# Interaction tower: a reordered prologue, eight half units for the last four steps, and first layers ahead of the gathered rows

## The diff under test

The loads of the small tables' ids go to ScalarE's DMA queue and the first two broadcast reads of the ids are issued there; the feature loads come behind them. The first features are turned after nine one-hot tiles. The dense features are split into their three bf16 parts once, in 96 rows of 512 columns, written to DRAM and read back eight times, where before VectorE and ScalarE made the parts on all rows of 3072 columns. The transposes of unit 0 stand before the last lookups, and its spreads wait for the copy of their part of `oh_t` alone. The units are four of 256 rows and eight of 128. In each unit both first layers of the unit before come ahead of the transposes, and the transposed rows are copied behind the first layers' copies. In the last unit the spreads and products come ahead of the second and third layers of the unit before.

The diff, with unchanged lines and the views of the new dense buffers left out:

```diff
@@ -63,6 +63,11 @@
 DENSE_PARTS = [(0, 0), (0, 1), (0, 2), (1, 0), (2, 0), (2, 1), (1, 1), (1, 2)]
 LOW = slice(4 * D, 6 * D)
+LOW_2 = slice(4 * D, 5 * D)
+DB = 512
+DENSE_BLOCKS, WEIGHT_BLOCKS = B // DB, N1 // DB
+DROWS = (DENSE_BLOCKS + WEIGHT_BLOCKS) * D
 DW = B + 2 * N1
 C_ID, C_SE, C_BD, C_ROW = 0, P, 4 * P, 4 * P + K
@@ -82,15 +87,19 @@
-X1_AFTER = 12
+X0_AFTER, X1_AFTER = 8, 42
+DENSE_LEFT_AFTER, DENSE_LOW_AFTER = 28, 33
 X_AHEAD = 3
 XB = 32
 X_BLOCKS, X_GROUPS = FPAD * H // XB, P // XB
 ALPHA_AFTER, C_AFTER = LAST_OF_PAIR[0], LAST_OF_PAIR[1]
-WHOLE = 5
+FIRST_E_AFTER = NCH - 4
+WHOLE = 4
 UNITS = [(s, 0, W) for s in range(WHOLE)] + [(s, at, P) for s in range(WHOLE, STEPS) for at in (0, P)]
 LAST = len(UNITS) - 1
 LAST_UNIT_OF = [max(u for u, unit in enumerate(UNITS) if unit[0] == s) for s in range(STEPS)]
@@ -104,12 +113,13 @@
 def uses_of(u):
-    layers = [("b", u - 1), ("y", u - 1)] if u > 0 else []
+    layer = [("b", u - 1)] if u > 0 else []
+    y = [("y", u - 1)] if u > 0 else []
     if u < LAST:
-        return [("eT", u)] + layers + [("a0", u), ("a1", u)]
+        return [("eT", u)] + layer + [("a0", u)] + y + [("a1", u)]
     if u == LAST:
-        return [("e0", u), ("e1", u)] + layers + [("e2", u), ("a0", u), ("a1", u)]
-    return layers
+        return [("e0", u), ("e1", u), ("e2", u)] + layer + [("a0", u), ("a1", u)] + y
+    return layer + y
 USES = [use for u in range(LAST + 2) for use in uses_of(u)]
@@ -121,10 +131,10 @@
         return [("eT", u)]
     a0, a1, b, y = [(name, u - 1) for name in ("a0", "a1", "b", "y")]
     if u < LAST:
-        return [a0, ("eT", u), a1, b, y]
+        return [a0, a1, ("eT", u), b, y]
     if u == LAST:
-        return [("e0", u), ("e1", u), a0, a1, b, y, ("e2", u)]
-    return [a0, a1, b, y]
+        return [("e0", u), a0, a1, ("e1", u), ("e2", u), b]
+    return [a0, a1, ("y", LAST - 1), b, y]
 def interaction_tower(nc, T, out):
...
...
@@ -237,6 +251,8 @@
         idx_dram = nc.dram_tensor("idx16", [NDENSE, B], F16, kind="Internal").ap()
+        dense_dram = nc.dram_tensor("dense_by_part", [DROWS, 3, DB], BF16, kind="Internal").ap()
         x_dram = nc.dram_tensor("x_by_f", [STEPS, XT * P, W], F32, kind="Internal").ap()
         block = ctx.enter_context(nc.Block())
@@ -263,36 +279,50 @@
                 src = x_dram[s, 2 * P * c:2 * P * c + rows * HALF_H].rearrange("(r o h) n -> r o (h n)", o=1, h=HALF_H)
                 sp.dma_start(xp[c][s % 2][:], src.to_broadcast([rows, times, HALF_H * W])).then_inc(x_in[c][s % 2], 16)
-            sp.dma_start(idx_flat[:], T["small_ids"].rearrange("t (a n) -> (t a) n", a=96 // NDENSE)).then_inc(idx_in, 16)
+            def load_dense_parts():
+                sp.wait_ge(dense_out, 16)
+                by_feature = dense_dram.rearrange("(a f) k n -> f k a n", f=D)
+                for n, (part, w_part) in enumerate(DENSE_PARTS):
+                    rows = dense_parts[D * n:D * n + D]
+                    sp.dma_start(rows[:, 0:B].rearrange("f (a n) -> f a n", n=DB), by_feature[:, part, 0:DENSE_BLOCKS]).then_inc(dense_ready, 16)
+                    sp.dma_start(rows[:, B:B + N1].rearrange("f (a n) -> f a n", n=DB), by_feature[:, w_part, DENSE_BLOCKS:]).then_inc(dense_ready, 16)
+                sp.dma_start(dense_parts[LOW_2, B + N1:].rearrange("f (a n) -> f a n", n=DB), by_feature[:, 2, DENSE_BLOCKS:]).then_inc(dense_ready, 16)
             sp.dma_start(ids[:, 0:SUB], ids_rows[:, 0:SUB]).then_inc(ids_in[0], 16)
+            sp.dma_start(small[:], T["alpha_and_tables"]).then_inc(small_in, 16)
+            sp.dma_start(const[:], T["const"]).then_inc(const_in, 16)
+            sp.dma_start(ids[:, SUB:], ids_rows[:, SUB:]).then_inc(ids_in[1], 16)
+            sp.dma_start(vectors[:], T["vectors"]).then_inc(vectors_in, 16)
+            sp.wait_ge(idx_out, 16)
             load_x_nat(0)
-            sp.dma_start(const[:], T["const"]).then_inc(const_in, 16)
-            sp.dma_start(small[:], T["alpha_and_tables"]).then_inc(small_in, 16)
-            sp.dma_start(ids[:, SUB:], ids_rows[:, SUB:]).then_inc(ids_in[1], 16)
-            sp.wait_ge(idx_cast, 1)
-            sp.dma_start(idx_dram.rearrange("t (a n) -> (t a) n", a=96 // NDENSE), idx_flat16[:]).then_inc(idx_out, 16)
-            load_x_nat(1)
-            sp.wait_ge(idx_out, 16)
-            for n in range(NDENSE):
+            for n in range(2, NDENSE):
                 sp.dma_start(idx[n], idx_dram[n:n + 1, :].to_broadcast([P, B])).then_inc(idx_all[n], 16)
-                if n == 1:
-                    sp.dma_start(vectors[:], T["vectors"]).then_inc(vectors_in, 16)
             sp.dma_start(sel_a_flat, T["sel_a"]).then_inc(sel_a_in, 16)
             sp.dma_start(sel_o_sb[:], T["const_b"][:, B_SO:B_SO + NOT * P]).then_inc(sel_o_in, 16)
+            load_x_nat(1)
+            for a in range(DENSE_BLOCKS + WEIGHT_BLOCKS):
+                sp.dma_start(dense[D * a:D * a + D], T["dense_and_weights"][0:D, DB * a:DB * a + DB]).then_inc(dense_in, 16)
             store_x_t(0)
             load_x_nat(2)
-            sp.dma_start(dense_w, T["dense_and_weights"]).then_inc(dense_in, 16)
             sp.wait_ge(x_t_out[0], 16 * X_GROUPS)
             for c in range(3):
                 load_x(c, 0)
-            store_x_t(1)
-            load_x_nat(3)
-            sp.wait_ge(x_t_out[1], 16 * X_GROUPS)
-            for c in range(3):
+            sp.wait_ge(dense_low, 1)
+            sp.dma_start(dense_dram, dense_part).then_inc(dense_out, 16)
+            for c in range(2):
                 last = LAST_OF_PAIR[c]
                 sp.wait_ge(oh_ready[last % NOH], last // NOH + 1)
+                if c == 0:
+                    store_x_t(1)
+                    load_x_nat(3)
+                    sp.wait_ge(x_t_out[1], 16 * X_GROUPS)
                 load_x(c, 1)
+            load_dense_parts()
+            last = LAST_OF_PAIR[2]
+            sp.wait_ge(oh_ready[last % NOH], last // NOH + 1)
+            load_x(2, 1)
             last = NCH - 1
             sp.wait_ge(oh_used[last % NOH], last // NOH + 1)
@@ -333,17 +363,22 @@
         @block.scalar
         def _(act):
+            act.dma_start(idx_flat[:], T["small_ids"].rearrange("t (a n) -> (t a) n", a=96 // NDENSE)).then_inc(idx_in, 16)
+            act.wait_ge(idx_cast, 1)
+            act.dma_start(idx_dram.rearrange("t (a n) -> (t a) n", a=96 // NDENSE), idx_flat16[:]).then_inc(idx_out, 16)
             act.wait_ge(small_in, 16)
             act.wait_ge(zeroed, 1)
             nc.scalar.activation(small_parts[:, :, 0, :], small[:], ACT.Copy).then_inc(small_hi, 1)
+            act.wait_ge(idx_out, 16)
+            for n in range(2):
+                act.dma_start(idx[n], idx_dram[n:n + 1, :].to_broadcast([P, B])).then_inc(idx_all[n], 16)
             act.wait_ge(small_left, 1)
             nc.scalar.activation(small_parts[:, :, 1, :], small_rest[:], ACT.Copy).then_inc(small_mid, 1)
-            def keep(n):
+            def keep(n, g):
                 last = LAST_OF_PAIR[n]
                 act.wait_ge(oh_used[last % NOH], last // NOH + 1)
-                for g in range(4):
-                    nc.scalar.activation(oh_t[:, n, g * 512:(g + 1) * 512], bank[g][:], ACT.Copy).then_inc(oh_kept, 1)
+                nc.scalar.activation(oh_t[:, n, g * 512:(g + 1) * 512], bank[g][:], ACT.Copy).then_inc(oh_kept, 1)
             def copy_sel():
                 act.wait_ge(const_in, 16)
@@ -374,10 +409,10 @@
             def cast_dense(n):
                 if n == 0:
-                    act.wait_ge(dense_in, 16)
+                    act.wait_ge(dense_in, 16 * (DENSE_BLOCKS + WEIGHT_BLOCKS))
                 else:
-                    act.wait_ge(dense_left, 3)
-                nc.scalar.activation(dense_parts[:], dense_w, ACT.Copy).then_inc(dense_cast, 1)
+                    act.wait_ge(dense_left, 1)
+                nc.scalar.activation(dense_part[:, n], dense if n == 0 else dense_rest, ACT.Copy).then_inc(dense_cast, 1)
             def copy_z(u):
                 wd = UNITS[u][2]
@@ -412,17 +447,21 @@
                     act.wait_ge(free, before + 1)
                     act.dma_start(out[step * W + at:step * W + at + wd].rearrange("b o -> o b"), y[0:1, s % 2, 0:wd]).then_inc(y_out[s % 2], 16)
-            copy_sel()
-            keep(0)
+            for g in range(4):
+                keep(0, g)
             copy_al()
             cast_dense(0)
-            keep(1)
+            cast_dense(1)
+            copy_sel()
+            for g in range(4):
+                keep(1, g)
             copy_c()
-            cast_dense(1)
-            keep(2)
-            for u in range(LAST + 2):
-                if u > 0:
-                    copy_z(u - 1)
+            for name, of in emptied_in(0):
+                empty(name, of)
+            for g in range(4):
+                keep(2, g)
+            for u in range(1, LAST + 2):
+                copy_z(u - 1)
                 for name, of in emptied_in(u):
```

(96 more changed lines are left out.)

## The computation

```python
e = jnp.stack([tbl_t[ids[:, t]] for t in range(16)], axis=1)      # (2048, 16, 16)
# z = _L0_rec_ref(e, r_x0, w, alpha, hv):
A = jnp.repeat(x0, s, axis=1)                                     # (b, 39*16, 16)
Bm = jnp.repeat(xl, f, axis=2).reshape(b, s * f, d)
z = jnp.einsum('bnh,bnd,nk,khd,kd->bkh', A, Bm, alpha, w, hv[..., 0])
h = jnp.concatenate([z.reshape(b, -1), dense_ctx], axis=1)        # (2048, 272)
h = jnp.maximum(h @ W_top1 + b_top1, 0.0)                         # 512
h = jnp.maximum(h @ W_top2 + b_top2, 0.0)                         # 256
y = h @ W_top3                                                    # (2048, 1)
```

## Baseline

| | before |
|---|---|
| median of 3 runs | 230.67 us (229.8 to 230.82) |
| profiled execution, its own time | 229.84 us |
| its span | 228.0 us |
| TensorE busy | 196.0 us (86%), 1940 matmuls |
| VectorE busy | 151.8 us (67%) |
| GpSimd busy (160 gathers) | 157.6 us (69%) |
| ScalarE busy | 58.0 us (25%) |
| mean granted TensorE clock | 0.993 |

### Profiler output for the unedited kernel

One profiled execution on the slowest core, in us unless ns is written; L12 is line 12 of the kernel. 1 busy time (PEld: TensorE's weight loads), 2 busy tenths in 40 slices (PEclk: granted clock), 3 DMA queues, 4 the chain that ended last, 5 costly groups with the idle time before them and its releaser, 6 DMA issues. The chain is left out here.

```text
span 228.0 us, 4605 instructions
## 1 busy us (share of the span) xinstructions
PE 196.0 (86%) x1940; PEld 138.1 (61%) x1940; DVE 151.8 (67%) x158; ACT 58.0 (25%) x145; POOL 157.6 (69%) x164
## 2 busy tenths in 40 slices
PE   0009799999676999899899979989999999998995
PEld 0006366595242586387377448648787979796873
DVE  3439999999969839819918933982718365472630
ACT  2210355055310132131041122213231323232322
POOL 3777777777877777777777777777777777775000
PEclk9999999999997999999999999999999999999999
DMA  5999999979590289998999969918954940000000
GB/s 156 242 318 404 241 416 388 218 191 324 144 262 7 52 182 325 365 225 295 331 198 398 240 142 352 220 16 218 346 125 170 322 83 10 9 9 9 0 3 0
DMA packets 36490, 45.38 MB, mean 199 GB/s; under 512 B 26635, under 2 KB 29942, under 8 KB 33142
## 3 DMA queue, kind: packets, MB, share of 16 engines
q1 hardware_dynamic: 31328, 43.76, 62.8%
q0 software_dynamic: 5120, 1.32, 5.3%
q10 hardware_dynamic: 22, 0.01, 0.0%
HBM read 39.80 MB, written 5.28 MB: 198 GB/s over the span
## 5 line engine op out<-in xcount | busy, mean ns | idle before, releaser
L319 POOL DMA_INDIRECT e_nat<-in_tbl_dram,ids x160 | 157.4, 984 | 51.3 <-issue 48.4
L502 DVE TENSOR_TENSOR prod<-x_odd,bank 128x1024 f32<-128x1024 f32 (+1 forms) x30 | 45.4, 1570 | 32.8 <-issue 26.1
L502 DVE TENSOR_TENSOR prod<-x_even,bank 128x2048 f32<-128x2048 f32 (+1 forms) x25 | 44.7, 1854 | 24.4 <-issue 21.9
L601 PE MATMUL bank<-prod,c_all 128*32 128x128 f32 (+1 forms) x880 | 47.3, 331 | 6.2 <-DVE prod L502 6.2
L529 PE MATMUL bank<-late,small_parts 125*64 125x512 bf16 x216 | 36.1, 402 | 18.2 <-DVE late L479 17.7
L529 PEld LDWEIGHTS bank<-late,small_parts 125*64 125x64 bf16 x216 | 20.0, 113 | 33.0 <-issue 18.0
L479 DVE TENSOR_SCALAR late<-x_odd,const 125x2048 bf16<-125x2048 f16 x54 | 36.3, 743 | 2.9 <-DMA x_odd<-idx 2.9
L601 PEld LDWEIGHTS bank<-prod,c_all 128*32 128x32 f32 x880 | 24.7, 110 | 20.4 <-DVE prod L502 10.9
L628 PE MATMUL bank<-z,late 128*128 128x128 f32 (+1 forms) x176 | 32.3, 328 | 0.0
L639 PE MATMUL bank<-h,late 128*128 128x128 f32 (+1 forms) x176 | 30.4, 325 | 0.1
L639 PEld LDWEIGHTS bank<-h,late 128*128 128x128 f32 x176 | 26.1, 191 | 2.7 <-ACT h L401 0.3
(11 more groups left out here) (46 smaller groups left out, 116.8 us busy)
## 6 DMA issues: line engine op xcount, KB each, us to landing
x_even<-x_by_f SPq DMA_DIRECT2D x12, 1024.0 KB, 12.2
x_odd<-x_by_f SPq DMA_DIRECT2D x12, 1024.0 KB, 9.7
x_by_f<-x_t SPq DMA_DIRECT2D x32, 160.0 KB, 4.6
x_nat<-in_r_x_dram SPq DMA_DIRECT2D x8, 624.0 KB, 5.3
x_odd<-idx SPq DMA_DIRECT2D x6, 512.0 KB, 7.4
e_nat<-in_tbl_dram,ids POOLq DMA_INDIRECT x160, 2.8
prod<-n_dense_and_weights_dram SPq DMA_DIRECT2D x1, 1536.0 KB, 8.3
prod<-in_sel_a_dram SPq DMA_DIRECT2D x1, 1280.0 KB, 11.8
```

The costliest lines, as they stand in the source:

```text
L319: nc.gpsimd.indirect_dma_start(e_nat[:, g, n * D:(n + 1) * D], None, T[f"tbl_{t}"], bass.IndirectOffsetOnAxis(ap=ids[:, g, t:t + 1], axis= ...
L502: nc.vector.tensor_tensor(piece[n % NPR][:, 0:HALF_H * wd].rearrange("p (h n) -> p h n", n=wd), x, e, ALU.mult).then_inc(prod_ready, 1)
L601: ins = nc.tensor.matmul(zp[32 * q:32 * q + 32, half * W:half * W + wd], c_all[:, k, pair, :], piece[n % NPR][:, pair * wd:(pair + 1) * wd ...
```

## On the chip

Run time went up by 5.4%.

| | before | after |
|---|---|---|
| median of 6 runs | 230.75 us (229.8 to 231.46) | 242.88 us (241.59 to 245.02) |
| ratio, 95% interval | | 1.0542 [1.0487, 1.0596] |
| profiled execution, its own time | 229.84 us | 244.21 us |
| its span | 228.0 us | 242.4 us |

The account below looks back on a forecast made before the run. TensorE was taken to bound the kernel from 16.5 us, with the gathers close behind near its end. The terms -7.5 + 6 + 2 - 2 gave -1.5 us, so 229.2 us, range 225.5 to 232.0.

Parts of the forecast that it names:

- The order of the layers: In 11 units no first layer covers ScalarE's copy of the transposed rows: TensorE idles 0.55 us each, 6 us more.
- The two units for one: A unit of 256 rows takes 18.8 us, two of 128 rows take 20.8: 2 us more.
- The prologue: Before unit 0: earlier ids end the lookups 5 us earlier, earlier transposes bring the first spread 2.5 us closer: 7.5 us less.
- The other term: Before unit 0: ids issued at about 6 us let comparisons start near 10, so the lookups end 5 us earlier.
- The last unit: At the kernel's end the wait for gathered rows and the older third layer leave the path: 2 us less.
- The strongest way to the other side: Idle 0.7 us in each of 11 units, prologue DMA traffic leaving 6 of 7.5 us: 232.4 us; slower had chance 0.25.

## Looking back

### Why the prediction was wrong

The forecast was 1.5 us faster; the change is 12.1 us slower. The main cause is what it does to the units: both halves of the older unit's first layer now stand ahead of the transposes, so that nothing covers ScalarE's copy of the transposed rows, and one more step is cut in two. With the new prologue relieved of its wait (features of step 1 turned and loaded early) the kernel still took 240.6 us against 230.9, and in its profile all of the difference lies behind the first spread of unit 1: 157.0 us from there to the end against 146.2 before, 10.8 us more, while that spread itself came at 82.0 against 81.8 us. Of the 10.8 us, 8.8 are the order of the first layers in nine units (periods with the new order less those with the order undone) and 4.1 the further cut, the rest of the new order in a unit and the last unit, less 2.1 us because waits for gathered rows shrank from 2.5 to 0.4 us.

- **The order of the layers, forecast at 6 us, is 9.9 us by its periods.** The mechanism was right: nothing covers ScalarE's copy of the transposed rows any more. The forecast took 0.55 us in 11 units; it is about 1 us in ten, as unit 0 had its idle time before and the last unit has an order of its own. The size was taken from unit 0, where the copy follows the transposes at once and TensorE idles 0.47 us. In the other units ScalarE must first finish two copies of the first layer (0.37 + 0.26 us), then 0.17 us of the row copy are waited for; TensorE waits 0.75 to 0.96 us, and the spreads behind it start slower (1.63 us for 14 matmuls instead of 1.40 to 1.48). With this order a unit of 256 rows takes 19.63 us and one of 128 rows 11.33 us, with the order undone 18.55 and 10.44 us. In whole kernels it is less: the new order alone, in the kernel before, took 237.0 us against 231.3; undone in the changed kernel, it gave 235.6 against 242.9. The slower units no longer wait for gathered rows, and the faster ones again do.
- **The two units for one, forecast at 2 us, cost 2.3 us with the order undone** (2 x 10.44 against 18.55), and 3.0 us in the new order (2 x 11.33 against 19.63), of which 0.7 is already counted with the order. This is read from the periods; the number of whole units was not changed by itself. Another 0.25 us in each half unit (10.44 against 10.19) is left with the order of the first layers undone. The contractions, the third spread and the second layer also have a new order in a unit; which of them costs it was not tried.
- **The prologue, forecast at 7.5 us less, gained 4.9 us and lost 8.9 in the unit behind it,** of which 1.1 us is the order of the layers. The ids came earlier as forecast (first comparison at 10.87 instead of 15.66 us), and the spreads follow the last lookup after 0.7 us instead of 3.2. The other term, how many microseconds earlier the lookups end, was 2.4 and not 5: their last copies begin at 57.5 instead of 59.9 us, for VectorE waited 1.27 us for the next ids behind its first comparison and 0.45 us for TensorE. The step that failed outright is that nothing was asked of the transfers that unit 0 needs. The features of step 1 are turned 30 one-hot tiles later, the queue stands behind that, and the DMA engines carry 96 GB/s from 35 to 48 us (264 before); then features, dense parts and network weights come together. TensorE waited 7.8 us for dense parts, its clock fell to 0.50, and the first spread of unit 1 came at 85.8 instead of 81.8 us. Loading the dense parts early moved the wait to the weights (3.6 us) and gave 0.6 us, within the scatter of the runs. Turning and loading the features early took the wait away, and unit 0 went from 27.6 to 19.7 us, but the lookups then ended 4.2 us later: 0.9 us by a later start, 1.0 us of waiting for the features, and 2.3 us more of VectorE waiting for TensorE, whose clock had been at 0.61 from 28 to 32 us (that this clock is the cause was not tried apart). In no profile did unit 1 begin earlier than before; whether some placement of these loads keeps both the early start and a free unit 0 stays open.
- **The last unit, forecast at 2 us less, gained nothing.** From the first spread of the last unit but one to the end are 27.8 us instead of 27.9. About 1 us of waiting for gathered rows in that stretch did go, but the new order lost as much: with the new order of the layers alone in the kernel before, which keeps the old last unit and has no such waits, that stretch is 26.9 us. The products of the last unit now stand in three groups with pauses of 0.56 and 1.30 us, as the third spread comes behind the older unit's second layer, and the last product ends 7.8 us after the first begins instead of 6.4. This is read from the traces; it was not tried alone.
- **The strongest way to the other side, 232.4 us, named the right mechanism and too small a price.** An idle time of 0.7 us in 11 units and a prologue that keeps 6 us leave out the 8.9 us of unit 0 and keep 2 us for the last unit that did not come.

### What to carry to other kernels

When an order is changed so that work is done ahead of a wait, ask what that work had been covering behind the wait: here one independent half of a layer hid a copy of 0.9 us in every unit, and the waits that it was moved ahead of came to 2.5 us in the whole kernel. A prologue that starts earlier is worth only what the first unit behind it keeps, so follow each transfer of that unit through its queue, past the semaphore waits that stand ahead of it in program order. A second trip through DRAM that frees an engine still has to be placed in a queue, and it can hold everything behind it.

### What the runs showed of the hardware

- **TensorE's clock.** With 1.92 us busy of 4 and then none, the granted clock was 0.64 in the idle stretch and 0.50, which is 1.2 GHz, in the one behind it, and a group of 16 contractions took 1.94 us where it takes 1.07 at full clock. In the kernel with the features early it was 0.61 in the stretch behind one with 1.75 us busy of 4; in the one with dense parts early and the order undone the same 1.75 us (68 to 72 us) were followed by 0.96, so the busy time of the stretch before does not settle it. In the changed kernel it came back to 1.00 near 80 us, after TensorE had worked at the low clock from 71.15 us on. The Trainium skill, TensorE: Matmul & The Clock Gate, section What's actually happening, says that the throttled state is the default and that activity releases it; the traces agree.
- **Gathers held by VectorE.** Next to the one-hot comparisons a gather normally takes 1.02 us instead of 0.94. In every kernel with the new dense split one or two of them took 10.8 to 11.5 us together, and ended 0.3 to 0.9 us after VectorE began another kind of work or stopped, though two of them had lasted through one such operation; in the three profiles with the old split (among them one with the new prologue) none took over 2.7 us. The Trainium skill, SBUF — State Buffer, section Who interferes with whom, says that VectorE in a two-port mode (`tensor_scalar` can be one) and GpSimd exclude each other from a shared pair of ports for a whole instruction. The long holds fit this in kind, but they last over several comparisons, while 1.02 us is the rule beside the same comparisons at other times. Why only the new dense split brings them was not settled. In the changed kernel TensorE waited for no gathered rows; with the dense parts early and the order undone it waited 1.8 us, the last gather being issued at 215.1 us as against 208.3 before.
